# One kernel, one core: token lists inverted by one-hot matmuls, rows gathered per block, attention 14 slots behind the experts

**Profile.** The page is one execution under the profiler, slowest core; times in us unless marked ns, Lnnn a source line. Parts: engine busy times, 40 slices in busy tenths (PEclk is TensorE's granted clock), DMA queues, the critical chain, the costliest instruction groups (busy, mean ns, idle before and its releaser), DMA issues.

```text
span 752.0 us, 14403 instructions
## 1 busy us (share of the span) xinstructions
PE 607.4 (81%) x4107; PEld 516.9 (69%) x4107; DVE 444.0 (59%) x950; ACT 275.3 (37%) x670; POOL 387.4 (52%) x395
## 2 busy tenths in 40 slices
PE   1674579999997999898979997679798932899980
PEld 1562257878885878798968886568776721788870
DVE  5649977878987886349384544257656411542322
ACT  3131132323221443255526653235447421344440
POOL 7177518888764564324536667223237773244441
PEclk9857689999998999899989999689899975999996
DMA  9741315454442344897946652696435313776516
GB/s 269 285 162 47 109 32 166 134 156 134 128 130 71 109 137 129 161 276 229 302 135 193 200 154 75 78 252 183 122 108 145 102 47 97 219 209 199 174 59 178
DMA packets 93161, 114.55 MB, mean 152 GB/s; under 512 B 21304, under 2 KB 67168, under 8 KB 92704
## 3 DMA queue, kind: packets, MB, share of 16 engines
q1 hardware_dynamic: 82064, 93.86, 44.3%
q0 software_dynamic: 9088, 18.76, 7.3%
q10 hardware_dynamic: 1936, 1.01, 0.6%
HBM read 87.48 MB, written 26.11 MB: 151 GB/s over the span
## 4 chain that ended last, share of the span: by engine, by line
PE 33%; DVE 5%; DMA 4%; issue 4%; POOL 3%; SPq 2%; ACT 1%; DVEq 0%; ACTq 0%; POOLq 0%
PE ps L769 11%; PE ps L790 10%; PE ps L776 3%; POOL sorted_tokens L522 2%; DMA fsc<-sorted_tokens 2%; PE ps L751 2%; PE ps L831 2%; PE ps L832 2%; DVE fsc L1460 1%; PE ps L723 1%; PE ps L845 1%; POOL results L528 1%; PE ps L847 1%; DMA wsb<-results 1%; DMA sorted_tokens<-xn,dst 1%
## 5 line engine op out<-in xcount | busy, mean ns | idle before, releaser
L528 POOL DMA_INDIRECT results<-fsc x156 | 157.3, 1008 | 248.3 <-ACT fsc L972 232.8
L769 PE MATMUL ps<-fsc,wsb 128*128 128x128 f32 x1248 | 175.7, 286 | 0.2
L769 PEld LDWEIGHTS ps<-fsc,wsb 128*128 128x128 f32 x1248 | 159.0, 200 | 7.4 <-issue 3.8
L522 POOL DMA_INDIRECT sorted_tokens<-xn,dst x128 | 129.0, 1008 | 40.5 <-issue 32.7
L1460 DVE TENSOR_TENSOR fsc<-ps,b1T 128x512 f32<-128x512 f32 x78 | 53.8, 690 | 145.6 <-PE ps L769 141.4
L790 PE MATMUL ps<-big,fsc 128*128 x624 | 89.0, 287 | 18.6 <-ACT fsc L972 17.4
L1455 DVE TENSOR_TENSOR fsc<-ps,fsc 128x512 f32<-128x512 f32 x78 | 53.3, 684 | 74.5 <-PE ps L776 74.5
L790 PEld LDWEIGHTS ps<-big,fsc 128*128 128x128 f32 x624 | 78.5, 197 | 25.7 <-issue 25.1
L972 ACT ACTIVATE fsc<-ps,fsc 128x128 f32<-128x128 f32 x156 | 56.2, 360 | 101.1 <-PE ps L790 101.1
L776 PE MATMUL ps<-fsc,wsb 128*128 128x128 f32 x624 | 84.9, 280 | 6.3 <-DVE fsc L1455 6.3
L964 ACT ACTIVATE fsc<-ps 128x128 f32<-128x128 f32 x156 | 42.6, 273 | 129.1 <-PE ps L751 129.1
(11 more groups left out here) (200 smaller groups left out, 745.7 us busy)
## 6 DMA issues: line engine op xcount, KB each, us to landing
wsb<-in_gu SPq DMA_DIRECT2D x78, 512.0 KB, 3.8
wsb<-in_w SPq DMA_DIRECT2D x78, 256.0 KB, 3.0
fsc<-sorted_tokens SPq DMA_DIRECT2D x156, 65.0 KB, 3.1
big<-results SPq DMA_DIRECT2D x24, 256.0 KB, 5.2
sorted_tokens<-wsb SPq DMA_DIRECT2D x2, 2535.0 KB, 11.3
results<-fsc POOLq DMA_INDIRECT x156
x<-in_x SPq DMA_DIRECT2D x4, 512.0 KB, 7.9
dw<-in_dw SPq DMA_DIRECT2D x1, 2048.0 KB, 18.9
```

Source lines behind the costliest of these rows:

```text
L522: pool.indirect_dma_start(lists[a], bass.IndirectOffsetOnAxis(ap=dst[2 * s + k][:, i % HT:i % HT + 1], axis=0), xn[:, t * ROW:(t + 1) * RO ...
L528: pool.indirect_dma_start(res_d, bass.IndirectOffsetOnAxis(ap=xg[n % NXG][:, TAG:TAG + 1].bitcast(u32), axis=0), yb[n % NYB], None).then_i ...
L769: ins = mm(bank[at][:, cols(fc)], ws[n % NWS][:, cols(fc)], xgT[n % NXT], start=True, stop=True)
```

**Starting point.**

- time, median of 3 runs: 753.64 us (752.93 to 754.05)
- the profiled execution: 753.73 us, span 752.0 us
- busy over the span: PE 607.4, PE weight loads 516.9, DVE 444.0, ACT 275.3, POOL 387.4 us
- list scatters on GpSimd (L522): 128, 129.0 us
- result scatters on GpSimd (L528): 156, 157.3 us
- prologue, 60 to 104 us (44 us): PE 20.50, DVE 39.38, POOL 22.11 us busy
- stage 0, 104 to 170 us: PE 66.00, DVE 50.23, POOL 50.91 us busy, granted clock 0.97
- end of stage 1, 465 to 500 us: PE 20.62 us busy of 35, granted clock 0.76
- end of stage 2, 605 to 640 us: PE 8.45 us busy of 35, granted clock 0.66

**Task.**

```python
xn = layernorm(x)                                   # x: (8, 512, 128)
# layer 0
q, k, v = split(xn @ Wqkv.T + bqkv)                 # 16 heads of 8
q, k = (elu(q) + 1 + 1e-4) / sqrt(8), elu(k) + 1 + 1e-4
num = einsum(q, cumsum(k v^T));  den = einsum(q, cumsum(k)) + 1e-4
attn = layernorm((num / den) @ Wout.T + bout) * gamma + beta
probs = softmax(xn @ gate_w.T);  top 2 of 8, weights normalised
ffn = sum over the two experts of weight * (down @ (up * gelu(gate)))    # 128 -> 2 x 512 -> 128
x = x + attn + ffn
# layer 1
xn = layernorm(x)
rnn = two minGRU layers over each sequence of 512
scores = l2norm(xn @ Wp.T) @ l2norm(sim).T / temperature;  top 2, softmax of the two
ffn = sum over the two experts of weight * (W2 @ gelu(W1 @ xn + b1) + b2)  # 128 -> 512 -> 128
x = x + rnn + ffn
```

**Change tried.**

- Each list is inverted on chip. VectorE makes two sets of one-hot matrices per 128 places (lane of the block, and block number times token row or weight); 32 small fp32 matmuls per stage, in four chunks, add up to the token row and the weight of every slot of the list; VectorE reads them into index tables.
- The normalised rows go to DRAM in token order, by plain DMAs. GpSimd gathers the 128 rows of a block by an indirect DMA, five blocks ahead. The scatters, the tags, the list fills and the SyncE loads are gone.
- Stage 0 begins when its own list is read. Only 4 of the 16 pairs of QKV tiles are ahead of it; the other 12, the features and the routing of the second half are placed in its slots. Of these pairs, ScalarE evicts some and GpSimd adds their bias.
- Attention runs 14 slots behind the experts, so its last tiles fall into stage 1. Lists of stages 1, 2 and 3 are read at slots 12, 28 and 32 of the stage ahead.

Cut to its core:

```diff
-ROW = D + 2
-TAG, WGT = D, D + 1
+ROW = D
-NXG, NXT, NYB, NHT = 12, 3, 4, 3
-NWS, W_AHEAD, T_AHEAD = 6, 4, 6
+NXG, NXT, NYB, NHT = 8, 3, 4, 3
+NWS, W_AHEAD, T_AHEAD = 6, 4, 5
+LAG = 14
+CHUNKS = 2 * HT // PIECE
+QKV_FROM = 4
+FEATURES_AT = (0, 1, 2, 3, 12, 13) + tuple(range(15, 35, 2))
+EXP_AT = {7: range(4, 10), 20: range(10, 16)}
...
+            def store_tokens(l, g):
+                xn_wait(sp, l, g)
+                sp.dma_start(stores[g // HG][g % HG * S:(g % HG + 1) * S, :].rearrange("(t p) d -> p t d", p=P), group(xn, g))\
+                    .then_inc(xs_in[2 * l + g // HG], 16)
+
+            for g in range(HG):
+                store_tokens(0, g)
...
-            def load_tokens(s, b):
-
-                n = s * NB + b
-                if n >= NXG:
-                    sp.wait_ge(y_out[(n - NXG) % NYB], 16 * ((n - NXG) // NYB + 1))
-                sp.dma_start(xg[n % NXG], lists[s % 2][b * P:(b + 1) * P, :]).then_inc(xg_in[n % NXG], 16)
...
-            def scatter(s, i):
-
-                l, a = divmod(s, 2)
-                k, t = i // HT, a * HT + i % HT
-                if i % PIECE == 0:
-                    piece = i // PIECE
-                    ts = slice(t, t + PIECE)
-                    if k:
-                        pool.wait_ge(listed[s][piece - 2], 16 * PIECE)
-                    elif l:
-                        pool.wait_ge(listed[s - 2][piece + 2], 16 * PIECE)
-                    c.link(pool.iota(col(xn[:].bitcast(i32), TAG)[:, ts], [[P, PIECE]], base=(k * NT + t) * P,
-                                     channel_multiplier=1))
-                    if i == 0:
-                        pool.wait_ge(weights_ready, s + 1)
-                    c.link(pool.tensor_copy(col(xn[:], WGT)[:, ts], wgt[2 * s + k][:, i % HT:i % HT + PIECE]))
-                if i % HT == 0:
-                    pool.wait_ge(dest_ready, 2 * s + k + 1)
-                if i == 0:
-                    xn_wait(pool, l, (a + 1) * HG - 1)
-                    pool.wait_ge((list_filled, retagged)[l][a], 16)
-                pool.indirect_dma_start(lists[a], bass.IndirectOffsetOnAxis(ap=dst[2 * s + k][:, i % HT:i % HT + 1], axis=0),
-                                        xn[:, t * ROW:(t + 1) * ROW], None).then_inc(listed[s][i // PIECE], 16)
+            def fetch(n):
+
+                s, b = divmod(n, NB)
+                if b == 0:
+                    pool.wait_ge(list_read, s + 1)
+                    pool.wait_ge(xs_in[s], 16 * HG)
+                after(pool, xgT_psum, n - NXG + 1)
+                pool.indirect_dma_start(xg[n % NXG], None, stores[s % 2],
+                                        bass.IndirectOffsetOnAxis(ap=tokens[s % 2][:, b:b + 1].bitcast(u32), axis=0))\
+                    .then_inc(xg_in[n % NXG], 16)
...
-            for i in range(2 * HT):
-                scatter(0, i)
-            for t in range(2):
-                if by_pool(t):
-                    outer(pool, t).then_inc(kvx_pool, 1)
+            def bias(u):
+                pool.wait_ge(qkv_raw, u + 1)
+                qk = pair_cols(u, 0, 2 * D)
+                pool.tensor_tensor(out=qk, in0=qk, in1=bqkvb[:, 0:2 * D].unsqueeze(1).to_broadcast([P, 2, 2 * D]), op=ALU.add)
+                for k in range(2):
+                    val = heads(value_cols(2 * u + k), HV)[:, :, 0:HE]
+                    ins = pool.tensor_tensor(out=val, in0=val, in1=heads(bqkvb[:, 2 * D:3 * D]), op=ALU.add)
+                ins.then_inc(biased_pool, 1)
+
+            normalise(2)
+            normalise(3)
+            for u in range(QKV_FROM):
+                bias(u)
+            for n in range(T_AHEAD):
+                fetch(n)
             for s in range(NS):
-                sent = 0
                 for b in range(NB + 1):
                     n = s * NB + b
-                    if s == 0:
-                        if b + 2 < NT and by_pool(b + 2):
-                            outer(pool, b + 2).then_inc(kvx_pool, 1)
-                        if b < HT:
-                            scatter(1, 2 * b)
-                            scatter(1, 2 * b + 1)
-                        if HT <= b < HT + B:
-                            add_beta(b - HT)
-                    if s < 2 and b in ADD_ATTENTION_AT[s]:
-                        add_attention(s * HG + ADD_ATTENTION_AT[s].index(b))
-                    if s == 1 and b == 1:
+                    i = n - LAG
+                    if b < NB and n + T_AHEAD < NS * NB:
+                        fetch(n + T_AHEAD)
+                    if s < 2 and b < NB:
+                        if 0 <= i + 2 < NT and by_pool(i + 2):
+                            outer(pool, i + 2).then_inc(kvx_pool, 1)
...
-                    if s in (1, 2) and b >= SCATTER_FROM[s + 1]:
-                        for _ in range(2 - (b - SCATTER_FROM[s + 1]) % 2):
-                            if sent < 2 * HT:
-                                scatter(s + 1, sent)
-                                sent += 1
...
+            def list_chunk(s, k):
+
+                hot, pick = one_hots(s)
+                out = bank[(M_BANK, 7)[s // 2]][:, 0:2 * NB]
+                pe.wait_ge(list_built, CHUNKS * s + k + 1)
+                if k == 0:
+                    pe.wait_ge(ranks_read, s + 1)
+                    if s >= 2:
+                        pe.wait_ge(proj_ready, (s - 1) * HG)
+                    after(pe, list_read, s)
+                for i in range(k * PIECE, (k + 1) * PIECE):
+                    ins = mm(out, hot[:, i * P:(i + 1) * P], pick[:, i * 2 * NB:(i + 1) * 2 * NB], start=(i == 0),
+                             stop=(i == 2 * HT - 1))
+                if k == CHUNKS - 1:
+                    ins.then_inc(list_psum, 1)
...
-            for u in range(2, HT // 2):
-                to_qkv(u)
-            ranks(1)
-            for u in range(HT // 2, NT // 2):
-                to_qkv(u)
-            pe.wait_ge(qkv_biased, NT // 2)
+            to_qkv(2)
+            to_qkv(3)
+            for k in range(CHUNKS):
+                list_chunk(0, k)
...
+                        if b + QKV_FROM < NT // 2:
+                            to_qkv(b + QKV_FROM)
+                        route_side(0, b)
...
+            def build_list(s):
+
+                hot, pick = one_hots(s)
+                hot, pick = hot.rearrange("p (i q) -> p i q", q=P), pick.rearrange("p (i c) -> p i c", c=2 * NB)
+                sh = P.bit_length() - 1
+
+                def per_token(a, n):
+                    return a.unsqueeze(2).to_broadcast([P, a.shape[1], n])
+
+                after(dve, list_psum, s)
+                if s >= 2:
+                    dve.wait_ge(y_added, (s - 1) * HG)
+                    dve.wait_ge(prod_ready, NT)
+                yield v.tensor_copy(dsti[0][:], dst[:])
+                yield v.tensor_scalar(dsti[1][:], dsti[0][:], sh, sh, ALU.logical_shift_right, ALU.logical_shift_left)
+                yield v.tensor_copy(base[:], dsti[1][:])
+                yield v.tensor_tensor(out=low[:], in0=dst[:], in1=base[:], op=ALU.subtract)
+                yield v.scalar_tensor_tensor(out=away[:], in0=token_row[:], scalar=float(s % 2 * HT * P), in1=dst[:], op0=ALU.add,
+                                             op1=ALU.subtract)
+                yield v.tensor_tensor(out=pick[:, :, NB:2 * NB], in0=block_at[:].unsqueeze(1).to_broadcast([P, 2 * HT, NB]),
+                                      in1=per_token(base[:], NB), op=ALU.is_equal)
+                yield v.tensor_tensor(out=pick[:, :, 0:NB], in0=pick[:, :, NB:2 * NB], in1=per_token(away[:], NB), op=ALU.mult)
+                yield v.tensor_tensor(out=pick[:, :, NB:2 * NB], in0=pick[:, :, NB:2 * NB], in1=per_token(wgt[s % 2][:], NB),
+                                      op=ALU.mult)
+                for k in range(CHUNKS):
+                    c.wait()
+                    mine = slice(k * PIECE, (k + 1) * PIECE)
+                    ins = v.tensor_tensor(out=hot[:, mine, :], in0=lane[:].unsqueeze(1).to_broadcast([P, PIECE, P]),
+                                          in1=per_token(low[:, mine], P), op=ALU.is_equal)
+                    ins.then_inc(list_built, 1)
+                    yield True
+
+            def read_list(s):
+
+                dve.wait_ge(list_psum, s + 1)
+                out = bank[(M_BANK, 7)[s // 2]]
+                v.tensor_copy(slot_wgt[s % 2][:], out[:, NB:2 * NB])
+                yield v.tensor_tensor(out=rows[s % 2][:], in0=out[:, 0:NB], in1=dummy_row[:], op=ALU.add)
+                v.tensor_scalar(tokens[s % 2][:], rows[s % 2][:], HT * P - 1, None, ALU.bitwise_and).then_inc(list_read, 1)
...
-            steps = route(0)
-            advance(steps)
-            advance(steps)
+            advance(picks(0))
             for k in (2, 3):
                 scales(0, k)
-                normalise(0, k)
-            features(0, HT // 2)
+            advance(places(0))
             read_scores(1)
-            steps = route(1)
-            advance(steps)
```

(179 more changed lines are left out.)

173 lines of the change are left out of this document (95 added, 78 removed).

**Estimate beforehand.** Between three waits for token lists, TensorE was taken as the bound. Terms 39 + 37 - 17 - 18 - 5 - 8 gave 28 less than 753.6, about 725 us; 722 was taken for slack in stage 1, range 698 to 742.

**Outcome.** New time over old: 1.010, so slower.

The changed kernel takes 761.13 us (median of 7 runs, 758.13 to 766.51) against 754.17 us before (752.93 to 754.94): 1.010 times as long, 95% interval 1.0067 to 1.0134. Slower, where 722 us was forecast.

What follows compares the result with a forecast made beforehand.

Steps and rivals of the forecast that it cites:

- first block earlier: Opening, before stage 0: first block at about 63 us instead of about 102, after building and reading its list; 39 us less.
- gaps before stages 2 and 3: TensorE's idle 9.6 us before stage 2 and 22.0 before stage 3 go, with some 5 of slow restart; 37 less.
- QKV in the blocks, and stalls: TensorE inside blocks: 24 QKV tiles add 17 us; VectorE, ScalarE and GpSimd queues in the first 14 slots add perhaps 5.
- three lists: TensorE inside blocks: three lists of 32 small matmuls, about 6 us each, 18 us added in all.
- two indirect DMAs a block: Stage 3: gather and result scatter need at least 2.52 us of GpSimd per block against 2.33; 39 blocks grow 8 us or more.
- The way to a slower end that the forecast named: GpSimd, in order, delays gathers; every block of all four stages waits a further 0.4 us (62 us), about 785 us; slower: 0.08.
- The hope that slack in stage 1 would hide a part of them: Stage 1: slack should hide part of the list work, so 722 us was taken instead of about 725.

**Why the prediction was wrong.**

The main cause of the measured outcome is that the work put into the blocks costs about 74 us, more than the 62 us that the earlier starts release. In three parts: GpSimd's gathers, which come too late (with plain loads in their place the kernel took 738.0 us, 23.1 less than the change's 761.1); the making of three lists (without it, 739.9 us, 21.2 less); and the QKV work with its waits. With the first two both out the kernel took 714.1 us, 47.0 less, so these two add. The third part is what then remains, 30 us in stages 0 and 1: no run put the QKV work back ahead of the blocks, and the remainder also holds the routing of the second half.

| term | forecast | found |
|---|---|---|
| first block earlier | -39 | -28.4 (103.8 to 75.4 us) |
| gaps before stages 2 and 3 | -37, restart included | -33.8 |
| QKV in the blocks, and stalls | +17 and +5 | +30 |
| three lists | +18 | +21.2 |
| two indirect DMAs a block | +8 | +23.1 |
| sum | -28 | +12.1 (profile +12.8, medians +7.0) |

The found terms are read partly from medians and partly from single profiled executions, so that their sum comes within 1 us of the profile is partly luck.

**The step that failed most: the gathers, put at 8 us over the 39 blocks of stage 3.** The forecast priced them by GpSimd's throughput, 2.52 us for a gather and a scatter against TensorE's 2.33 us a block. The throughput was right: the pair takes 2.57 us. The step left out the lead, the time from a gather's start to the transpose that takes its rows. In GpSimd's program a gather stands behind the scatter of an older block, which waits for that block to be evicted, two blocks behind the gates in stage 3. At the start of that stage GpSimd stood for 8.72 us before the first result, with the next gather behind it:

```profile
641.14 1.00 POOL L522 DMA_INDIRECT results<-fsc,rows  x1 [8.72 <-ACT fsc L1021]
642.45 0.95 POOL L515 DMA_INDIRECT fsc<-sorted_tokens,tokens  x1 [0.30 <-issue]
```

From there on, five blocks ahead in the program were 2.6 to 5.7 us ahead in time (655.42 to 657.97 and 694.96 to 700.68), one to two blocks, and a gather takes 2.8 us (median) to land. So a gather that is issued or lands a little late stops TensorE. Four stops of 2.1 to 2.2 us make 8.7 of the 15.1 us that TensorE waits for gathers in stage 3; the gathers that they waited for landed 4.1 to 4.8 us after their start. After three of the four the granted clock was 0.53 to 0.62 over the next 3.5 to 3.8 us: between 697.2 and 701.0 us it was 0.56, after 1.00 in the 4.2 us ahead of it, in which TensorE had idled 2.2 us. After the stop that ended at 665.0 us it stayed at 1.00.

```profile
693.00:697.20 4.20, 1.98 (x18) 1.79 (x17) 0.69 (x1) 1.25 (x4) 3.29 (x4) 1.00 0.58 181
697.20:701.00 3.80, 3.80 (x19) 3.76 (x20) 0.69 (x1) 0.98 (x3) 0.98 (x2) 0.56 0.25 72
```

With the gathers 7 blocks ahead and nothing else changed, the kernel took 745.5 us: 15.6 of the 23.1 us came back, and it was then 0.9% faster than before. So about two thirds of the cost of the gathers is a lead that is too short. The other 7.5 us may be GpSimd's pace or what plain loads save elsewhere; no run tells these apart. The way to a slower end that the forecast named (gathers late behind other work on GpSimd, 0.4 us for each block of all stages) was the right mechanism, with a chance of 8% for any slower end. It was 23.1 us over 156 blocks, 0.15 us each, mostly in stage 3, where GpSimd does little else. Stage 3 alone grew by 16.1 us, twice the 8 forecast.

**The first block at 75.4 us, not at 63.** About half of the 12.4 us was lost on VectorE: by the forecast's terms (routing done at 37.8, 6 us for the scores of the second half, 10 us for the one-hot operands) it was to end at about 54 us, but the scores were read at 47.1 us and the operands took until 60.2. The other half was lost behind that, where the forecast counted only the last one-hot matmuls and one gather, and took the others to be hidden behind VectorE. The first matmul began at 55.3 us, TensorE had been idle for 3 us, and nearly all 32 ran at 1.2 GHz, in 13.4 us (windows of the opening after):

```profile
47.00:55.30 8.30, 5.36 (x9) 2.39 (x8) 7.84 (x11) 2.90 (x8) 4.45 (x3) 0.67 0.92 338
55.30:68.80 13.50, 13.40 (x64) 13.19 (x64) 4.94 (x3) 2.75 (x4) 5.24 (x4) 0.52 0.00 1
58.00:68.70 10.70, 10.70 (x51) 10.51 (x50) 2.24 (x2) 2.12 (x3) 2.54 (x2) 0.50 0.00 0
```

The 64 records are the 32 matmuls in two passes. The same matmuls take 7.6 us of TensorE for the list read in stage 2 (bursts of 2.01, 3.69 and 1.91 us), at a granted clock of 1.00. The Trainium skill, TensorE: Matmul & The Clock Gate, Part 1, gives the two levels, 1.2 and 2.4 GHz, and says that the clock follows how busy TensorE has been. The 0.52 here is close to the lower level, after 3 us of idle; but the clock then stayed at 0.50 from 58.0 to 68.7 us, although TensorE was busy all that time (the third row), and no run shows why. At the 7.6 us of the full clock they would have ended some 6 us earlier (an estimate from the two times). The tables were read at 69.4 us, and the transposes of the first three blocks, which stand ahead of the first gates in TensorE's program, each waited for a gather, at 72.5, 73.8 and 75.1 us; the gates began at 75.4.

**QKV in the blocks, 30 us and not 22.** The QKV products were priced right (17 us forecast, 17.5 measured). The waits were not: with the gathers and the three lists out, TensorE still idles 11.1 us more in stages 0 and 1 than before, 6.7 of them at two waits for VectorE, which now does the features inside the slots (294.4 us busy there, 246.8 before). A small part can go with GpSimd's tensor operations. An operation that takes VectorE 0.69 us at its best took 4.34 us while GpSimd ran three instructions in a row (timeline after, VectorE and GpSimd):

```profile
203.13 0.96 POOL L515 DMA_INDIRECT fsc<-sorted_tokens,tokens  x1 [0.30 <-issue]
...
203.73 4.34 DVE L1430 TENSOR_TENSOR scr<-scr,den 128x512 f32<-128x512 f32 x1
...
204.11 2.19 POOL L327 TENSOR_TENSOR scr<-big 128x1152 f32<-128x1152 f32 x1
...
206.24 1.27 POOL L529 TENSOR_TENSOR x<-x,betab 128x512 f32<-128x512 f32 x1
```

The block in which this falls took 11.7 us in place of 5.4. But the same operation already took up to 2.34 us in the kernel before, and its eight together are only 2.0 us longer after (9.7 against 7.7). The Trainium skill, SBUF — State Buffer, section "SBUF: two separate sides", describes a port pair that VectorE and GpSimd hold in turn for whole instructions, when VectorE has two operands in SBUF and GpSimd's operation reads SBUF; this row fits it, with 4.34 against 0.69 us. How much of the 11 us is this and how much is VectorE's longer program is not shown: no run took GpSimd's tensor operations away alone.

**What held.** The gaps before stages 2 and 3 went as forecast (34 of 37 us), since the lists are ready before the stage ends. The lists cost what was forecast within about 3 us (21.2 against 18), though a list's matmuls took 7.6 us and not the 6 put for them. The hope that slack in stage 1 would hide a part of them did not hold: taking three lists out gave all of 21 us.

**What to carry to other kernels.**

Work that is moved out of an idle stretch into a busy one was paid in full here (30 us for 17.5 us of QKV matmuls, 21.2 for three lists); look first whether the trace shows slack on the very engine that it lands on, and price each moved piece at the stage that receives it, with the waits that it brings. For a prefetch in an engine's program order, count the lead in time from the instruction that stands ahead of it and its wait, not from the index that it fetches: two more blocks of lead were worth 15.6 us here. Compare that time with how long one transfer takes to land: leads of 2.6 to 5.7 us against landings of 2.8 us left little for a late one. Price a burst of matmuls after an idle stretch at the lower clock: here 13.4 us in place of 7.6.

**What the runs showed of the hardware.**

An indirect gather of 128 rows of 512 bytes costs GpSimd what a list scatter did before, 0.96 us and 0.30 us of issue. A gather's landing is uneven: by the semaphore records of the changed kernel its last part came 2.4 to 6.2 us after its start, with a median of 2.8. Three of the four late ones that stopped TensorE in stage 3 had every recorded part but one in by 2.8 us, and the last came 1.8 to 2.0 us behind. Each time a 16 KB packet of the queue of instructions had just begun (at 662.3, 694.8 and 728.6 us); that it held the part up is not shown. A wait of 2.2 us for a gather could cost TensorE more than the wait: the next gates took 1.80 us instead of 1.13, though after another such wait they took 1.13. Fp32 matmuls with only 78 columns took 7.6 us for 32 in stage 2, 0.24 us each, about as much as those with 128 columns (four in 1.06 us): narrow products save almost nothing here. Two of the three costs, gathers and lists, were taken out one by one, and they add to within 3 us (44.3 alone, 47.0 together), although they share engines.
